# Six attention bodies in the text of a loop that runs five times, in place of one body thirty times

**Profiler page.** One profiled execution on the slowest core, in us unless ns is written; L12 is line 12 of the kernel. 1 busy time (PEld: TensorE's weight loads), 2 busy tenths in 40 slices (PEclk: granted clock), 3 DMA queues, 4 the chain that ended last, 5 costly groups with the idle time before them and its releaser, 6 DMA issues. The chain is left out here.

```text
span 3939.6 us, 69966 instructions
## 1 busy us (share of the span) xinstructions
PE 3287.8 (83%) x26062; PEld 1283.5 (33%) x26062; DVE 3525.4 (89%) x3828; ACT 3612.2 (92%) x2272; POOL 114.0 (3%) x147
## 2 busy tenths in 40 slices
PE   6778888888888888888888888888888888888668
PEld 3443333333333333333333333333333333333234
DVE  4769999999999999999999999999999999999846
ACT  5559999999999999999999999999999999999955
POOL 2400000000000000000000000000000000000012
PEclk9879999999999999999999999999999999999979
DMA  2000000000000000000000000000000000000001
GB/s 54 1 22 8 1 8 8 8 9 8 9 8 8 9 1 9 8 8 8 8 9 8 1 8 9 8 8 9 8 8 8 9 1 8 9 8 1 1 1 43
DMA packets 26385, 36.42 MB, mean 9 GB/s; under 512 B 1248, under 2 KB 21728, under 8 KB 26080
## 3 DMA queue, kind: packets, MB, share of 16 engines
q1 hardware_dynamic: 26080, 31.56, 2.4%
HBM read 10.58 MB, written 4.19 MB: 4 GB/s over the span
## 5 line engine op out<-in xcount | busy, mean ns | idle before, releaser
L827 ACT ACTIVATE ex<-st 128x2048 f32<-128x2048 f32 x1888 | 3409.4, 1896 | 142.9 <-PE att_psum L912 104.8
L912 PE MATMUL att_psum<-ex,v_now 128*32 128x512 f32 x16384 | 2022.7, 614 | 532.5 <-ACT ex L827 521.0
L912 PEld LDWEIGHTS att_psum<-ex,v_now 128*32 128x32 f32 x16384 | 439.5, 110 | 1743.0 <-issue 1016.6
L983 DVE COPY st<-att_psum 128x1024 f32<-128x1024 f32 x256 | 305.4, 1219 | 114.3 <-PE att_psum L878 108.7
L1046 DVE STREAM_TRANSPOSE turned<-att_psum 128x512 f32<-128x512 f32 x512 | 356.2, 705 | 14.9 <-PE att_psum L912 3.7
L878 PE MATMUL att_psum<-qs,km 32*128 32x256 f32 x2048 | 316.2, 440 | 4.3 <-issue 2.9
L971 DVE TENSOR_REDUCE peak<-att_psum 128x4 f32<-128x1024 f32 x256 | 306.7, 1219 | 6.2 <-PE att_psum L863 5.6
L878 PEld LDWEIGHTS att_psum<-qs,km 32*128 32x128 f32 x2048 | 219.1, 212 | 194.8 <-issue 154.9
L863 PE MATMUL att_psum<-km,qs 32*128 32x256 f32 x2048 | 276.0, 398 | 0.5 <-DVE peak L971 0.5
L863 PEld LDWEIGHTS att_psum<-km,qs 32*128 32x128 f32 x2048 | 182.6, 187 | 174.5 <-issue 117.4
L1023 DVE SCALAR_TENSOR_TENSOR ex<-frac 128x2048 f32<-128x2048 f32 x96 | 220.1, 2292 | 3.3
(11 more groups left out here) (158 smaller groups left out, 2355.2 us busy)
## 6 DMA issues: line engine op xcount, KB each, us to landing
rows<-ft SPq DMA_DIRECT2D x32, 512.0 KB, 3.1
gp<-in_groups_dram SPq DMA_DIRECT2D x32, 163.0 KB, 2.2
x<-in_x_dram SPq DMA_DIRECT2D x8, 512.0 KB, 7.4
out_dram<-x SPq DMA_DIRECT2D x4, 1024.0 KB, 5.1
params<-in_params_dram SPq DMA_DIRECT2D x1, 632.0 KB, 6.6
early<-in_early_dram SPq DMA_DIRECT2D x1, 392.0 KB, 3.8
```

The source lines that it names most:

```text
L827: nc.scalar.activation(ex[:, turn % 4].rearrange("p b k q -> p (b k q)"), st[:, pair, c % HPP].rearrange("p b q -> p (b q)"), ACT.Exp, sca ...
L912: ins = nc.tensor.matmul(psum[STRIP * b:STRIP * (b + 1), bank, :], v_now[:, b, kc, h * HPP + jj, :], ex[:, slots[0]:slots[1] + 1:slots[1] ...
L983: ins = nc.vector.tensor_copy(st[:, h, :, b, :], banks)
```

**Timings so far.**

- median of 3 runs: 3920.22 us (3910.72 to 3933.54)
- profiled execution: 3941.62 us, span 3939.6 us
- ScalarE (ACT) busy: 3612.2 us (92%)
- VectorE (DVE) busy: 3525.4 us (89%)
- TensorE (PE) busy: 3287.8 us (83%), mean granted clock 0.956
- ACT exponentials, L827: 1888 of 1896 ns, idle before them 142.9 us
- PE times V, L912: 16384 of 614 ns, idle before them 532.5 us

**Reference program.**

```
x = x + 0.5 * ffn(layernorm(x))
x = x + attention(layernorm(x))
x = x + 0.5 * ffn(layernorm(x))

# attention: 16 heads of 8 features, 16 channels of wavelength
Q, K, V = projections(x)
for wl in 16 channels:
    m = cos(phase_modulators[wl])                  # one factor per head
    scores = einsum('bhqd,bhkd->bhqk', Q * m, K * m) / sqrt(8)
    scores = scores * cos(2.7e-12 * scores * scores)
    acc += softmax(scores) @ V * interference_weights[wl]
out = (acc / 16) @ Wo + bo
```

**Patch.** The loop runs over five stretches, and its text holds six bodies. The number of the body, once the loop register itself, is now six times the loop register plus one to six. The first and the last body stay outside the loop. The function serves ScalarE, TensorE and VectorE; the loop of the queue that loads the inputs of the bodies is as it was.

```diff
 BODIES = QUADS * GROUPS
+
+
+UNROLL = 6
...
         def body_loop(eng, body):
             body(0, True, False)
-            with eng.Fori(1, BODIES - 1) as i:
-                body(i, False, False)
+            with eng.Fori(0, (BODIES - 2) // UNROLL) as stretch:
+                for n in range(UNROLL):
+                    body(stretch * UNROLL + (n + 1), False, False)
             body(BODIES - 1, False, True)
```

**After the run.** The kernel now needs 1.4% less time.

| | before | after |
|---|---|---|
| median | 3915.47 us (4 runs, 3897.17 to 3933.54) | 3860.43 us (4 runs, 3858.60 to 3865.03) |
| profiled execution | 3941.62 us, span 3939.6 us | 3858.60 us, span 3856.8 us |

The ratio of the times is 0.986, with a 95% interval of 0.9828 to 0.9892: 1.4% faster. The spread shrank too, from 36 us to 6 us.

The account below looks back on a forecast made before the run. The prediction took ScalarE's exponentials to bound the middle bodies, counted the removed jumps' direct cost as almost all slack, and took some 17 us off for three to four spared clock falls, giving 3903 us, range 3855 to 3948.

Parts of the forecast that it names:

- ScalarE sets the time and waits for TensorE behind a fall: In the 30 middle bodies ScalarE is the bound, 106.5 us of exponentials per body; it waited 104.8 us for TensorE.
- Some 15 disturbed bodies at 5.4 us: Before the change, some 15 bodies with late score matmuls run 5.4 us longer each, explaining 82 us of ScalarE's waiting.
- Sparing three to four of 15 bodies, 17 us: At body boundaries, TensorE's shorter gap spares three to four of 15 the fall of the clock, saving some 17 us.
- The size of the gap: TensorE's idleness at a body's end shrinks from 2.0 to about 1.6 us without the jump back and its register work.
- The direct cost of the jump: Removing 25 of 29 backward jumps saves directly at most 25 x 0.4 = 10 us, almost all slack behind ScalarE.
- The other side: Longer register expressions in waits delay TensorE's issue; clock falls at seven more bodies, 7 x 5.4 us, 3958 us; slower: chance 0.18.

**Why the prediction was right on the side and in its mechanism, and low on the size.**

The forecast was 3903 us, 17 us less than before; measured were 3860.43 us, 55 us less. That lies inside the range, 5 us above its lower end, for which the forecast gave no sum.

**The main cause.** TensorE's jump back at the end of a body lengthens an idle gap that is already there. TensorE has only the products of the last exponentials to compute, and stands idle for 1.86 us ahead of a body's first cell even without a jump. With a jump it was 1.92 to 2.46 us, and at 20 of 29 jumps the granted clock then fell to 0.50, the lower level of 1.2 GHz. Score matmuls took up to twice as long (16 of them 3.90 us in place of 2.00), ScalarE ran out of scores, and a body with a fall of 10 us or more took 111.3 to 112.9 us in place of 107.3. After the change four jumps are left, and two falls. With TensorE's loop alone changed the kernel took 3857.9 us against 3911.4; with only ScalarE's and VectorE's loops changed it took 3914.3.

**ScalarE sets the time and waits for TensorE behind a fall: right.** It was read from 59 exponentials back to back per body and from 104.8 us of waiting. That wait fell to 31.4 us.

**"Some 15 disturbed bodies at 5.4 us": right in the count and, by some luck, in the sum.** The record of the clock in the trace of before has 15 falls of 10 us or more at body boundaries, and five short ones. The 15 bodies were on average 5.0 us longer than an undisturbed one of 107.33 us, 74 us together, and the five with a short fall, which the forecast did not have, add 6 us: 80 us in all, against 82 in the forecast.

**Sparing three to four of 15 bodies, 17 us: the step that failed.** The forecast had the shorter gap spare a fourth of the falls, and gave no row for that share. Instead, no boundary without a jump had a fall, and only two of the four jumps left had one. In the two profiled executions the bodies with falls were 80 us longer than undisturbed ones before and 8 us after, 72 us less. The profiled execution of before was a long one: the medians differ by 55 us, and less the direct cost of the jumps, 9 to 12 us by the estimate below, the falls make up some 43 to 46 of them.

**The size of the gap: the forecast had it shrink from 2.0 to about 1.6 us; it shrank to 1.86.** The 2.0 us came from one boundary; the mean of the 29 was 2.14. The 0.4 us between the end of the exponential and the first matmul was put down to the jump, but about 0.25 us of it is there at straight boundaries too, those between two looped bodies with no jump between them. That a step of 0.3 us is enough was shown with five more waits on TensorE in the changed kernel, which lengthened the gap to about 2.2 us without a jump: falls came back at 16 of 26 straight boundaries and the kernel took 3902.0 us.

**The direct cost of the jump, "at most 10 us, almost all slack": the bound was about right, the slack was not.** After the change a straight body repeats every 106.98 us. Before, an undisturbed body across a jump took 107.33 us at the one that the forecast used, and 107.46 us as the mean of nine. That is 25 x 0.35 = 9 us or 25 x 0.48 = 12 us, an estimate, and all of it is paid. The longer gap is indeed slack (with 2.19 us of it and the clock up, a body took 106.99 us). What is paid seems to lie behind it: after a jump TensorE halts again after two of the score matmuls, mostly for 0.15 to 0.47 us, and ScalarE then stands still for 0.06 to 0.73 us ahead of its seventh exponential. Some 0.08 us per body belongs to the loops of ScalarE and VectorE: with TensorE's loop alone changed a straight body took 107.06 us. With two matmuls of constants in the gap and all jumps kept, the kernel took 3875.5 us with two short falls left, so 36 us can be had from the clock without any jump removed.

**The other side, longer register expressions in the waits: did not show.** A straight body, 106.98 us, is the shortest of all, and its gap of 1.86 us is no longer than the 1.88 us at the one straight boundary of a looped body before, where the loop was entered.

The Trainium skill, in the page "TensorE: Matmul & The Clock Gate", section "A second HAM failure mode: psum-queue depth-cycling", tells of another kernel, with bf16 matmuls, in which small idle stretches between groups of matmuls were enough to send the clock down and up again. The trace agrees that short idle stretches are enough: before, 20 falls at gaps of about 2 us, one per body, while TensorE was 83% busy over the span.

What stays open is which of the jumps has a fall: a gap of 1.96 us had one and a gap of 2.42 us had none, so the length of the gap alone does not decide it.

**What to carry to other kernels.**

Read the granted clock in stretches of a few microseconds around each place where TensorE idles at a regular point, not as a mean over the span: 0.97 over the stage hid 20 falls. Where the clock falls after a loop's jump, unroll TensorE's stream alone (here 3857.9 us against 3911.4), or fill the gap with spare matmuls (3875.5 us), and look for the gain in the engine that waits behind it. A delay that is slack for the data can still cost time through the clock.

**What was not expected of the hardware.**

A gap of 1.86 to 1.90 us had no fall at any looped straight boundary, and one of 2.18 to 2.34 us had falls at 16 of 26. At the jumps of the kernel before, gaps of 1.96 us already had one. At the same place of the same loop, 0.3 us more of idleness took the falls from none to 16 of 26.

VectorE crossed the jump of the short loop without idle time, but at each of the four jumps of the long one it stood still for 1.56 to 1.81 us, for nothing that the profile shows. Its timeline at a jump before, and then at one after:

```profile
1009.28 0.28 DVE L1095 TENSOR_SCALAR v_const<-v_next 128x256 f32<-128x256 f32 x1
1009.47 0.71 DVE L1046 STREAM_TRANSPOSE turned<-att_psum 128x512 f32<-128x512 f32 x1
...
994.69 0.28 DVE L1099 TENSOR_SCALAR v_const<-v_next 128x256 f32<-128x256 f32 x1
996.66 0.72 DVE L1050 STREAM_TRANSPOSE turned<-att_psum 128x512 f32<-128x512 f32 x1 [1.69 <-issue]
```

The Trainium skill, in the page "Runtime: NRT & Kernel Launch", section "Instruction fetch mechanics", says that a branch taken to a target outside the instructions held near the engine must fetch them before it goes on. The 1.69 us agree with that; that it is the fetch was not tested. It cost little here, as there are only four such jumps and changing VectorE's and ScalarE's loops alone left the time at 3914.3 us against 3911.4.
